# Two transformer layers with routed experts: layer 0's expert weights and rows as fp16 halves, a product on GpSimd

### Which function is being tuned?

```python
# layer 0: F = 408, biases everywhere; gp_w, up_w: (8, 408, 128), down_w: (8, 128, 408)
h = silu((xf @ gw.T + gb) * (xf @ uw.T + ub))
acc = acc + w[:, None] * (h @ dw.T + db)          # w is zero but for the two best experts of a row
...
# layer 1: H = 352, no biases; W1, W3: (8, 352, 128), W2: (8, 128, 352)
h = silu(x @ W1.T) * (x @ W3.T)
out = h @ W2.T
...
x = x + attention0(xn, W_qkv) + experts0(xn, ...)   # xn = layernorm(x)
x = x + attention1(xn, ...) + experts1(xn, ...)
```

### What does the change do?

Both layers now scatter the normalised rows as two fp16 halves side by side (512 bytes a row, as before); the second half is formed by a VectorE subtraction per row tile in the projection. Layer 0's weights are loaded in 8 rounds, rounded to fp16 by ScalarE and subtracted by VectorE during the first half of its attention; before, they were loaded straight into place. TensorE turns the two fp16 halves of a tile, and layer 0 forms three fp16 up products per half of the hidden width instead of one fp32 product. The two halves of the down weights lie side by side, so that the high half of the hidden values meets both in one 256-column product and the low half adds a 128-column product; the two columns of sums are added by ScalarE and VectorE. Layer 0's down bias becomes a row of the weights, against a row of ones. Layer 0's product of the two biased up results moves from VectorE to GpSimd, and its hidden values are split by one VectorE subtraction. In layer 1 the copy of the turned tile moves from ScalarE to VectorE, and the last chunk of the hidden values is padded with zeros from 96 to 128 rows. The first attention half is written out in full instead of as a loop, and layer 0's pipeline gets one stage more.

```diff
-        slots_in = [dram("slots_in0", [NSLOT, D]), dram("slots_in1", [NSLOT, D])]
+        slots_in = [dram("slots_in0", [NSLOT, 2 * D], F16), dram("slots_in1", [NSLOT, 2 * D], F16)]
...
+        def round_hi_act(act, l, r):
...
+            whole, hi, _ = round_of_weights(l, r)
+            act.activation(hi, whole, ACT.Copy).then_inc(weights_hi[l], 1)
+
+        def round_lo_dve(dve, l, r):
+            dve.wait_ge(weights_hi[l], r + 1)
+            whole, hi, lo = round_of_weights(l, r)
+            dve.tensor_tensor(lo, whole, hi, ALU.subtract).then_inc(weights_split[l], 1)
+
+        def moe_pool(pool):
...
+            def product(j, k):
+                pool.wait_ge(s["both_ready"], j + 1)
+                if not known_below(j, 2):
+                    pool.wait_ge(s["hid_ready"], j - 1)
+                pool.tensor_tensor(pre[:, k, :], both[:, k, 0, :], both[:, k, 1, :], ALU.mult).then_inc(s["pre_ready"], 1)
+            tile_loop(pool, 0, NTILE, product, unroll=8, tail=5)
...
-                        in_=XN[:, n, :], in_offset=None).then_inc(s["scattered"], 16)
+                        in_=XH[:, n, :], in_offset=None).then_inc(s["scattered"], 16)
+            if l == 0:
+                moe_pool(pool)
...
-                pe.transpose(PS[:, 4, 0:P], xe[:, k, :], ident[:]).then_inc(s["xe_t"], 1)
+                    pe.wait_ge(s["xeT_ready"], j)
+                for i in range(2):
+                    mm = pe.transpose(PS[:, 4, 64 * i:64 * i + 64].bitcast(F16), xe16[:, k, i, :], identh[:])
+                mm.then_inc(s["xe_t"], 1)
...
+                for x, w in PARTS:
                     for c in range(2):
-                        mm = pe.matmul(PS[:, 2 * k + c, 0:FW], rows, from_[:, bass.ds(e, 1), c * FW:(c + 1) * FW],
-                                       start=(l == 0 or (x, w) == PARTS[0]), stop=(l == 0 or (x, w) == PARTS[-1]))
+                        mm = pe.matmul(PS[:, 2 * k + c, 0:FW], xeT_parts[:, k, x, :],
+                                       w_in_parts[l][w][:, bass.ds(e, 1), c * FW:(c + 1) * FW],
+                                       start=((x, w) == PARTS[0]), stop=((x, w) == PARTS[-1]))
...
+                bank = PS[:, 6, 0:2 * D]
+                for c, m in enumerate(chunks):
+                    with_bias = m + 1 if l == 0 and c == 0 else m
+                    pe.matmul(bank, hidT[0:with_bias, k, 0, c, :], w_dn_parts[l][0:with_bias, bass.ds(e, 1), c, :],
+                              start=(c == 0), stop=False)
+                    mm = pe.matmul(bank[:, D:2 * D], hidT[0:m, k, 1, c, :], w_dn_parts[l][0:m, bass.ds(e, 1), c, 0:D],
+                                   start=False, stop=(c == len(chunks) - 1))
                 mm.then_inc(s["dn_done"], 1)
+
+            late_by = 1 if l == 0 else 0
...
+                if not last:
+                    turn_in(j + 2, (load + 2) % 4)
                 if not (last and j == NTILE - 1):
                     up(j + 1, 1 - k)
-                if not last:
-                    turn_in(j + 2, (load + 2) % 4)
-                turn_hidden(j, k)
-                if not known_below(j, 1):
-                    down(j - 1, 1 - k)
+                if not known_below(j, late_by):
+                    turn_hidden(j - late_by, (k + late_by) % 2)
+                if not known_below(j, late_by + 1):
+                    down(j - late_by - 1, (k + late_by + 1) % 2)
...
-                act.activation(XN[:, bass.ds(n, 1), :], xn_fixed[:, k, :].unsqueeze(1), ACT.Copy).then_inc(s["xn_ready"], 1)
+                act.activation(XH[:, bass.ds(n, 1), 0:D], xn_fixed[:, k, :].unsqueeze(1), ACT.Copy).then_inc(s["xn_ready"], 1)
...
+            def copy_small(j, k):
+                act.wait_ge(s["dn_done"], j + 1)
+                if not known_below(j, 2):
+                    act.wait_ge(s["ye_ready"], j - 1)
+                act.activation(ye_lo[:, k, :], PS[:, 6, D:2 * D], ACT.Copy).then_inc(s["ye_part"], 1)
+
+            def step0(j, k):
                 last = isinstance(j, int) and j >= NTILE - 2
+                if not known_below(j, 3):
+                    copy_small(j - 3, 1 - k)
                 if not last:
                     copy_xeT(j + 2, k)
+                silu(j, k)
+                if not known_below(j, 1):
+                    copy_hidT(j - 1, 1 - k)
...
+            def rest_of_row(n, k):
+                dve.wait_ge(s["xn_ready"], n + 1)
+                dve.tensor_tensor(XH[:, bass.ds(n, 1), D:2 * D], xn_fixed[:, k, :].unsqueeze(1), XH[:, bass.ds(n, 1), 0:D],
+                                  ALU.subtract).then_inc(s["xn_rest"], 1)
+
             def step(n, k):
                 if not (isinstance(n, int) and n >= NT - 2):
                     normalise(n + 2, k)
                 if l == 1 and not known(n, 0):
                     latent_rest(n - 1, 1 - k)
+                if not (isinstance(n, int) and n == NT - 1):
+                    rest_of_row(n + 1, 1 - k)
                 copy_v(n, k)
...
+            def rest_of_hidden(j, k):
+                dve.wait_ge(s["hidT_ready"], j + 1)
+                rows, cols = (CH0[0], 4 * P) if l == 0 else (P, 3 * P)
+                dve.tensor_tensor(hidT[0:rows, k, 1, :, :].rearrange("p a b -> p (a b)"), PS[0:rows, 5 + 2 * k, 0:cols],
+                                  hidT[0:rows, k, 0, :, :].rearrange("p a b -> p (a b)"),
+                                  ALU.subtract).then_inc(s["hid_rest"], 1)
...
+            def step0(j, k):
+                if not known_below(j, 3):
+                    sum_down(j - 3, 1 - k)
                 if not (isinstance(j, int) and j == NTILE - 1):
+                    biased(j + 1, 1 - k)
                 if not known_below(j, 1):
+                    rest_of_hidden(j - 1, 1 - k)
+
+            def step1(j, k):
+                if not (isinstance(j, int) and j >= NTILE - 2):
+                    copy_xeT(j + 2, k)
+                if not known_below(j, 2):
+                    sum_down(j - 2, k)
+                if not (isinstance(j, int) and j == NTILE - 1):
+                    product(j + 1, 1 - k)
+                rest_of_hidden(j, k)
```

More of the change, by code:

```diff
@@ L122, in two_layers @@
         expert_of = [sb("expert_of%d" % l, [P, NTABLE], I32) for l in range(2)]
[L124 to L131, removed]
+        W_IN, W_DN = [NE * 2 * F0, NE * 2 * F1], [NE * len(CH0) * D, NE * len(CH1) * D]
+        weights = sb("weights", [P, W_IN[0] + W_DN[0]])
+        halves = weights[:].bitcast(F16)
+        w_in_parts = [[halves[:, i * W_IN[l]:(i + 1) * W_IN[l]].rearrange("p (e f) -> p e f", e=NE) for i in range(2)]
+                      for l in range(2)]
+        w_dn_parts = [halves[:, 2 * W_IN[l]:2 * (W_IN[l] + W_DN[l])].rearrange("p (e c x) -> p e c x", e=NE, x=2 * D)
+                      for l in range(2)]
         xe = sb("xe", [P, 4, D])
+        xe16 = xe[:].rearrange("p k d -> p (k d)").bitcast(F16).rearrange("p (k i d) -> p k i d", k=4, i=2)
         xeT = sb("xeT", [P, 2, P])
-        xeT_parts = xeT[:].rearrange("p k t -> p (k t)").bitcast(F16).rearrange("p (k i t) -> p k i t", k=2, i=2)
+        xeT16 = xeT[:].rearrange("p k t -> p (k t)").bitcast(F16).rearrange("p (k c) -> p k c", k=2)
+        xeT_parts = xeT16.rearrange("p k (i t) -> p k i t", i=2)
         ye = sb("ye", [P, 2, D])
         gat = sb("gat", [P, 4, D])
-        zeros = gat[:].rearrange("p a b -> p (a b)")
+        zeros = gat[:].rearrange("p a b -> p (a b)").bitcast(F16)
         ARENA = 30400
@@ L162, in two_layers, with experts_buffers @@
         routing = [routing_buffers()]
-        at[0] = work
[L165 to L172, removed]
+        HID = [F0, len(CH1) * P]
+        def experts_buffers(l, chunks):
+            pre = carve(2 * (F0, F1)[l]).rearrange("p (k f) -> p k f", k=2)
+            hid = carve(2 * HID[l]).rearrange("p (k f) -> p k f", k=2)
+            hidT = carve(2 * chunks * P, F16).rearrange("p (k i c t) -> p k i c t", k=2, i=2, c=chunks)
+            return pre, hid, hidT, carve(2 * D).rearrange("p (k d) -> p k d", k=2)
+        at[0] = work
+        both = carve(2 * 2 * F0).rearrange("p (k c f) -> p k c f", k=2, c=2)
+        experts = [experts_buffers(0, len(CH0))]
+        after_experts0 = at[0]
         b_in = carve(NE * 2 * F0).rearrange("p (e f) -> p e f", e=NE)
[L174 to L180, removed]
         heads = carve(HEADS * RANK)[0:RANK, :].rearrange("p (h s) -> p h s", h=HEADS)
@@ L183, in two_layers @@
         head_mean = carve(RANK)[0:RANK, :]
+        ROUNDS = 8
+        staged = [[carve(4 * F0) for _ in range(2)]]
+        at[0] = after_experts0
+        gat0 = carve(8 * D).rearrange("p (i d) -> p i d", d=D)
         at[0] = 0
         y_fixed, yT, o_tmp = [carve(2 * 4 * P).rearrange("p (k i c) -> p k i c", k=2, i=4) for _ in range(3)]
-        ROUNDS, SHARE = 8, W1 // 8
         at[0] = 0
-        staged = [carve(SHARE) for _ in range(2)]
+        staged.append([carve(4 * F1) for _ in range(2)])
         at[0] = BATCH * SEQ
@@ L205, in two_layers @@
```

(222 more changed lines are left out.)

67 lines of the change are left out of this document (15 added, 52 removed).

### Where does the old version spend its time?

The page is one execution under the profiler, slowest core; times in us unless marked ns, Lnnn a source line. Parts: engine busy times, 40 slices in busy tenths (PEclk is TensorE's granted clock), DMA queues, the critical chain, the costliest instruction groups (busy, mean ns, idle before and its releaser), DMA issues. The chain is left out here.

```text
span 1491.9 us, 32435 instructions
## 1 busy us (share of the span) xinstructions
PE 1287.8 (86%) x8628; PEld 752.6 (50%) x8629; DVE 1021.7 (68%) x3000; ACT 772.7 (52%) x1879; POOL 261.7 (18%) x267
## 2 busy tenths in 40 slices
PE   5598699999994658888888999898999989999997
PEld 4376477777663413366665444444444444444445
DVE  5734366665565898766665788787887878878843
ACT  4454344444443506644444665566655656556664
POOL 0077100000575067400001000111101111001130
PEclk9899899999997857999999999999999999999998
DMA  9611111111121013211111000000000000000001
GB/s 319 266 51 48 43 46 45 44 46 37 42 53 53 1 40 107 71 51 53 56 53 34 2 4 7 8 8 8 6 3 8 8 8 8 1 8 8 9 23 57
DMA packets 65040, 64.82 MB, mean 43 GB/s; under 512 B 11222, under 2 KB 56982, under 8 KB 64598
## 3 DMA queue, kind: packets, MB, share of 16 engines
q1 hardware_dynamic: 54428, 37.68, 8.3%
q0 software_dynamic: 10528, 26.23, 5.4%
HBM read 34.38 MB, written 29.23 MB: 43 GB/s over the span
## 5 line engine op out<-in xcount | busy, mean ns | idle before, releaser
L1256 ACT ACTIVATE arena<-PS 128x384 f32<-128x384 f32 (+3 forms) x768 | 347.4, 492 | 238.2 <-PE PS L1137 214.8
L1113 PE MATMUL PS<-arena 128*128 (+4 forms) x768 | 234.5, 339 | 42.2 <-DVE arena L1321 25.3
L1133 PE MATMUL PS<-arena 128*128 128x384 f16 (+3 forms) x768 | 259.4, 338 | 10.3 <-ACT arena L1256 9.1
L1134 PE MATMUL PS<-arena 66*128 66x384 f16 (+3 forms) x768 | 257.7, 336 | 0.0
L475 PE MATMUL PS<-weights,xeT 128*128 x710 | 188.6, 396 | 30.9 <-issue 13.6
L324 POOL DMA_INDIRECT gat<-slots_out,slot x64 | 60.5, 945 | 771.2 <-DVE X L930 564.4
L1341 DVE TENSOR_REDUCE maxima<-PS 128x1 f32<-128x512 f32 x256 | 160.1, 682 | 9.7 <-PE PS L1113 9.6
L1154 PE MATMUL PS<-arena 128*32 128x512 f32 (+3 forms) x1536 | 163.7, 498 | 0.4 <-ACT arena L1256 0.4
L1113 PEld LDWEIGHTS PS<-arena 128*128 128x128 f16 x768 | 74.8, 99 | 151.8 <-DVE arena L1321 36.1
L1133 PEld LDWEIGHTS PS<-arena 128*128 (+1 forms) x768 | 75.4, 98 | 150.4 <-ACT arena L1256 76.9
L313 POOL DMA_INDIRECT slots_in<-XN,slot x128 | 127.9, 1000 | 123.0 <-DVE slot L798 77.4
(11 more groups left out here) (174 smaller groups left out, 1893.6 us busy)
## 6 DMA issues: line engine op xcount, KB each, us to landing
slots_in<-gat POOLq DMA_DIRECT2D x2, 4608.0 KB, 29.5
xe<-slots_in SPq DMA_DIRECT2D x142, 64.0 KB, 1.8
slots_out<-ye SPq DMA_DIRECT2D x142, 64.0 KB, 1.6
arena<-in_w SPq DMA_DIRECT2D x8, 544.0 KB, 3.8
weights<-in_w_in SPq DMA_DIRECT2D x1, 3264.0 KB
arena<-in_b_in SPq DMA_DIRECT2D x1, 3264.0 KB
X<-in_x SPq DMA_DIRECT2D x4, 512.0 KB, 6.7
slots_in<-XN,slot POOLq DMA_INDIRECT x128, 2.2
```

What stands on the lines that cost most here:

```text
L1113: fill(u, lambda: pe.matmul(PS[:, bank, 0:width], lt_hl[:, k, h, i * P:(i + 1) * P], lat_hi[:, bass.ds(b * SEQ + c * 512, width)], start=T ...
L1133: pe.matmul(where, lat_hi[:, keys], lt_hl[:, k, h, queries], start=True, stop=False)
L1134: mm = pe.matmul(where, lat_lo[0:RANK + 2, keys], lt_hm[0:RANK + 2, k, h, queries], start=False, stop=(lo > 0))
L1256: act.activation(prob1[j % 2][:, h, lo:lo + width], PS[:, e % 3, 0:width], ACT.Exp, scale=RANK ** -0.5).then_inc(exp1_done, 1)
```

### What were the times without the change?

| | |
|---|---|
| time, median of 3 runs | 1493.17 us |
| the profiled execution's span | 1491.9 us |
| busy: TensorE, VectorE, ScalarE, GpSimd | 86%, 68%, 52%, 18% |
| 160 to 325 us (layer 0's experts): TensorE, VectorE, ScalarE busy | 160.2, 100.0, 78.9 of 165 us |
| 480 to 560 us (end of layer 1's projection and after): the same | 49.9, 71.0, 27.3 of 80 us |
| 640 to 810 us (layer 1's experts): the same | 145.6, 103.6, 72.1 of 170 us |
| 15 to 50 us (layer 0's projection): the same | 32.6, 20.3, 26.4 of 35 us |

### What happened to the run time?

Change in run time: +3.2%.

The changed kernel took 1541.8 us (median of 4 runs, 1538.89 to 1543.59) against 1493.24 us (median of 4 runs): 1.032 times the time before, 95% interval 1.0306 to 1.0335, or 48.6 us slower. The profiled execution's span went from 1491.9 to 1539.5 us.

The account below looks back on a forecast made before the run. TensorE was taken to bound layer 0's experts, with VectorE nearly binding after the change. Savings of 36 and 12 us less costs of 8 and 3 gave 37 us off 1493: 1456 us, range 1438 to 1476.

Parts of the forecast that it names:

- the period would fall to about 2.23 us, 41 us over 71 tiles: Layer 0's experts: TensorE's tile period falls from 2.81 us, with up products saving 0.30 and down products 0.28.
- 36 us less had been counted: Layer 0's experts: the gain entered in the sum, 36 of the 41 us, since VectorE nearly binds as well.
- The 5 us that the forecast held back: Layer 0's experts: only 36 of 41 us counted, as VectorE would need about 1.98 us of a 2.23 us tile.
- Layer 1's experts: Six wider down products replace nine, one subtraction replaces two: 0.17 us saved per tile of 2.29, 12 us in all.
- The extra VectorE subtraction in the projections: Both projections: about 0.25 us more per row tile, costing about 8 us in layer 1 and 3 in layer 0.
- Splitting layer 0's weights: Beside the first attention half, after which TensorE waited 15.3 us for scattered rows anyway: should cost nothing.
- The product on GpSimd: Layer 0's experts: unpriced; if it drew the period to 3.4 us, the kernel would take about 1536 us.

### Why was the prediction wrong?

**The main cause.** The change starts its expert loops at tile 4 instead of 2, and so the loads of eight entries of the table of experts (one 4-byte entry per tile) into registers, every fourth tile, start 8 bytes past a multiple of 16 instead of at one. Such a load took 1.94 us instead of 0.59. With the table moved 8 bytes, and all else of the change kept, the kernel took 1470.99 us instead of 1541.8 ("with the loads restored" below); the same move put on the kernel before slowed it from 1493.43 to 1552.0 us. The change is therefore worth 22.4 us, and the address takes 70.8 us from it: 41.5 in layer 0's experts, 28.0 in layer 1's. In layer 0, 21.5 us of that is idle time of TensorE and about 20 us its clock, which fell from 2.4 to 1.2 GHz after 12 of the 16 holes of 2.0 to 2.4 us that the loads left.

**The step that failed** is "the period would fall to about 2.23 us, 41 us over 71 tiles", from the 2.81 us between two tiles of layer 0's experts before. The period was right: 2.25 us in the trace, from six fp16 up products and the wider down products. It holds within a group of four tiles only, as the 2.81 us did. The forecast multiplied the difference by all 71 tiles and had no term for what stands between the groups, the load, so a longer load was charged at nothing. The load's line is unchanged, but its start depends on the loop's first tile, which the change moved. With the load at 1.94 us, layer 0's experts took 16.6 us more, where 36 us less had been counted.

**A second, smaller miss in the same sum.** Even with the loads restored, layer 0's experts gained 24.9 us (218.6 to 193.7), not the 36 that were counted. The load cost something before as well: the tile at a load took 3.1 or 3.5 us by turns instead of 2.81, about 8 us over 16 loads. One such place in the kernel before (down products of two tiles, up products between them):

```profile
251.85 1.06 PE L499 MATMUL PS<-weights,arena 102*128 x8
252.96 1.63 PE L475 MATMUL PS<-weights,xeT 128*128 x4
...
254.97 1.06 PE L499 MATMUL PS<-weights,arena 102*128 x8
```

There TensorE's load (251.8 to 252.4 us) ran beside down products that lasted to 252.91. With the loads restored, a load that starts at 241.6 us meets down products that end at 241.71; the tile at a load takes 3.2 or 3.6 us instead of 2.25, about 19 us over 16 loads, and at the loads TensorE idles 14.0 of 170 us, waiting for no other engine. That is some 10 us of the 41. And the pipeline's extra stage costs about 4.5 us at its ends: from the first turned tile to the first down product 11.2 instead of 9.5 us, from the last bias add to the first gather 11.4 instead of 8.6.

The 5 us that the forecast held back because VectorE "nearly binds" were not needed for that: VectorE was busy for 1.88 us a tile (1.98 had been estimated), and TensorE waited 1.5 us for it in those 170 us. With the loads restored, 1470.99 us lies 15 us above the forecast of 1456, inside its range; the 11 us missing here are most of that.

**What the register load takes.** The Trainium skill, in "DMA: Bandwidth & Descriptors", section "Latency and other measured facts", gives a floor of about 600 ns for a `tensor_load`. The eight-register load at a multiple of 16 bytes took 0.59 us; the one-register load took 0.31, under that floor. The page states no condition on the address, and the runs here show one.

**Layer 1's experts**: 12 us were forecast, 11.5 came with the loads restored (184.8 to 173.3). With the slow loads 16.5 us were lost there.

**The extra VectorE subtraction in the projections**: 3 us were forecast for layer 0, and the routing was ready 2.7 us later (72.7 instead of 70.0 us after the start). For layer 1, 8 us were forecast; the whole stretch from layer 0's first gather to layer 1's first turned output grew by 2.7 us. VectorE had been busy for 71 of 80 us in part of that stretch; how much of it held the projection up was not measured.

**Splitting layer 0's weights** was forecast to cost nothing beside the wait for the scattered rows. That held, more narrowly than the 15.3 us promised: TensorE came to this wait at 161.5 us instead of 144.2 and still waited 4.7 us for the rows. The scatter itself, from its first instruction to the first turned tile, took 91.9 instead of 87.9 us, which was not forecast and is not explained here.

**The product on GpSimd** was named as the strongest way to a slower kernel. It took 1.05 us a tile, and with the loads restored the tiles kept 2.25 us within their groups, with TensorE's instructions back to back: it does not set the pace. That the measured 1541.8 us lies close to the 1536 that the forecast gave for a slow product on GpSimd is chance.

**What stays open.** After layer 1's experts the changed kernel took 688.5 instead of 683.4 us. With the loads restored it still took 687.7, while the kernel before with its table moved 8 bytes took 683.2: these 4 to 5 us belong to another part of the change, and no run isolated it.

### What carries over to other kernels?

When a loop's first index, its unrolling or its pipeline depth changes, look up every address that is worked out from it, also in lines that the diff does not touch: a register load that moved off a multiple of 16 bytes cost 70.8 us here, and the rest of the change gave 22.4. Price a pipelined loop over its whole repeating unit (here four tiles with one load), not over its best tile. An "issue" hole that comes back at a fixed count of tiles was the sequencer's own work here; the rows of register loads showed it, though no engine counts as busy in them.

### What did the runs show of the hardware that was not expected?

A load of eight consecutive 4-byte entries into registers took 0.59 us when it began at a multiple of 16 bytes from the start of the buffer that holds the table (0.592 with the table moved by 16), and 1.94 us at 4 or 8 bytes past one; on VectorE's queue 0.60 and 1.85 to 1.88 us. The slow form comes to 1.94 / 8 = 0.24 us an entry; that it is split into single reads is a guess.

The stall costs more than the load's extra length. In the change 16 loads of 1.35 us more each, 21.6 us, made layer 0's experts 41.5 us longer, since TensorE ran at its lower level of 1.2 GHz after 12 of the 16 holes.
